# Grouped attentions: scores and crosses as three rounded passes instead of one full f32 product

**Trace summary.** The page is one execution under the profiler, slowest core; times in us unless marked ns, Lnnn a source line. Parts: engine busy times, 40 slices in busy tenths (PEclk is TensorE's granted clock), DMA queues, the critical chain, the costliest instruction groups (busy, mean ns, idle before and its releaser), DMA issues. The chain is left out here.

```text
span 1301.4 us, 30899 instructions
## 1 busy us (share of the span) xinstructions
PE 1216.3 (93%) x13076; PEld 894.7 (69%) x13076; DVE 788.1 (61%) x1467; ACT 560.5 (43%) x988; POOL 379.2 (29%) x325
## 2 busy tenths in 40 slices
PE   6999998989999999999999999999998978998988
PEld 3469995558987678788867766677774445676545
DVE  5765556764346683633347666999557566864762
ACT  3632233675555663443333342232423464542651
POOL 0155302116741100555530004554103225422100
PEclk9999999999999999999999999999999999999999
DMA  4000003019007001000038053000036412200000
GB/s 129 4 3 4 4 4 111 22 54 194 1 1 219 2 3 32 6 1 1 1 111 230 2 161 112 2 2 2 2 139 183 124 35 60 55 21 33 2 1 33
DMA packets 81048, 68.39 MB, mean 53 GB/s; under 512 B 24968, under 2 KB 76880, under 8 KB 80784
## 3 DMA queue, kind: packets, MB, share of 16 engines
q1 hardware_dynamic: 78096, 63.63, 17.4%
q0 software_dynamic: 768, 2.10, 0.5%
q10 hardware_dynamic: 2048, 0.70, 0.2%
HBM read 53.82 MB, written 8.39 MB: 48 GB/s over the span
## 5 line engine op out<-in xcount | busy, mean ns | idle before, releaser
L2034 PE MATMUL ps<-rounded 128*128 128x512 f32 x384 | 91.2, 393 | 2.0 <-POOL rounded L2067 1.0
L1767 PE MATMUL ps<-fixed 128*128 128x512 bf16 x367 | 90.7, 389 | 1.8 <-PEq L78 1.8
L2034 PEld LDWEIGHTS ps<-rounded 128*128 128x128 f32 x384 | 70.9, 188 | 20.3 <-POOL rounded L2067 5.4
L1328 PE MATMUL ps<-rounded 128*128 128x512 f32 x288 | 70.9, 399 | 0.4 <-DVE rounded L1382 0.3
L1328 PEld LDWEIGHTS ps<-rounded 128*128 128x128 f32 x288 | 53.1, 188 | 13.6 <-issue 2.0
L1767 PEld LDWEIGHTS ps<-fixed 128*128 128x128 bf16 x367 | 35.4, 100 | 39.1 <-issue 7.7
L2067 POOL TENSOR_TENSOR rounded<-weights,rounded 128x256 fp32r<-128x256 f32 x32 | 23.6, 757 | 130.8 <-ACT rounded L2085 130.8
L1419 POOL TENSOR_TENSOR fixed<-fixed,cross 128x1024 f32<-128x1024 f32 x16 | 38.0, 2373 | 80.0 <-DVE cross L1360 79.9
L2174 DVE TENSOR_TENSOR work<-work,ps 128x512 f32<-128x512 f32 x32 | 22.0, 688 | 62.0 <-ACT work L2102 59.9
L1708 POOL TENSOR_TENSOR work<-weights,work 64x512 f32<-64x512 f32 x32 | 41.2, 1286 | 55.2 <-DMA work<-work 29.1
L1955 DVE SCALAR_TENSOR_TENSOR fixed<-ps,work,fixed 128x256 f32<-128x256 f32 x64 | 27.8, 479 | 46.7 <-PE ps L1858 46.6
(11 more groups left out here) (518 smaller groups left out, 2998.0 us busy)
## 6 DMA issues: line engine op xcount, KB each, us to landing
weights<-in_L_ffn_masksT SPq DMA_DIRECT2D x32, 256.0 KB, 6.3
weights<-in_L_ffn_fc_w SPq DMA_DIRECT2D x16, 256.0 KB
weights<-in_L_xattn_Wq SPq DMA_DIRECT2D x2, 2048.0 KB, 9.6
weights<-in_L_xattn_WoT SPq DMA_DIRECT2D x2, 2048.0 KB, 11.4
work<-work SPq DMA_DIRECT2D x64, 64.0 KB, 2.0
sorted_in<-work SPq DMA_DIRECT2D x1, 3072.0 KB, 14.6
work<-sorted_in SPq DMA_DIRECT2D x12, 256.0 KB, 3.0
sorted_out<-work SPq DMA_DIRECT2D x12, 256.0 KB, 2.2
```

The costliest lines, as they stand in the source:

```text
L1328: last = nc.tensor.matmul(ps[:, a, :], m[:, u % 2, c, a, :], of[:, c, half * BANK:(half + 1) * BANK], start=c == 0 and n == 0, stop=c == K ...
L1767: k.nc.tensor.matmul(k.ps[:, bank, :], k.ident16, k.causal, start=True, stop=True)
L2034: last = nc.tensor.matmul(ps[:, 2 * (n % 2) + i, :], a[:, q % 2, i, c, :], b[:, c, half * BANK:(half + 1) * BANK], start=c == 0 and part = ...
```

**Old kernel.**

| what | us |
|---|---|
| median of 3 runs (lowest, highest) | 1305.03 (1302.13, 1307.4) |
| the profiled execution: its time, its span | 1303.15, 1301.4 |
| PE busy in the span | 1216.3 (93%) |
| DVE, ACT, POOL busy | 788.1, 560.5, 379.2 |
| `scores`, L373, PE busy, both stages | 36.3 (256 records) |
| `cross`, L395, PE busy, both stages | 22.8 (256 records) |
| `top`, L525, DVE, 32 of 1225 ns | 39.2 |
| `lift`, L336, ACT: 32 of 576 ns; DVE: 32 of 693 ns | 18.4; 22.2 |
| `query`, L483, ACT, 16 of 585 ns | 9.4 |
| `spread`, L453, POOL, 16 of 1044 ns | 16.7 |

**Computes.**

```python
# x: (16, 64, 256), ctx_512: (16, 64, 64); 32 query heads of 8, 8 key heads of 8
qh = q.reshape(b, s, KVH, G, D).transpose(0, 2, 3, 1, 4)
kh = k.reshape(b, s, KVH, D).transpose(0, 2, 1, 3)
vh = v.reshape(b, s, KVH, D).transpose(0, 2, 1, 3)
scores = jnp.einsum('bkgsd,bktd->bkgst', qh, kh) * scale
attn = jax.nn.softmax(scores, axis=-1) / DROPOUT
out = jnp.einsum('bkgst,bktd->bkgsd', attn, vh)
```

**Change tried.** Keys and queries are each held twice, as a rounded part (`top`, type fp32r) and what the rounding left (`rest`). Each f32 product of `scores` and `cross` becomes three rounded ones, added up in PSUM. ACT makes the rounded keys and queries, DVE subtracts to make the rests, and POOL spreads both parts of the keys. Three of the four lifts of a tile go to ACT, one stays on DVE. PE now waits for `rested` where it waited for `queried`.

```diff
-    def lift(eng, copy, s, j, half):
+    def lift(eng, copy, s, j, own):
         eng.wait_ge(s["topped"], j + 1)
-        for low in lows[2 * half:2 * half + 2]:
-            copy(qa[low, j % 3, ...], bc(ps[low, 6, 0:D], 1, 2)).then_inc(s["lifted"], 1)
+        for low in lows[own]:
+            copy(qa_top[low, j % 3, ...], bc(ps[low, 6, 0:D], 1, 2)).then_inc(s["lifted"], 1)
...
+    passes = ((qa_top, kb_top), (qa_rest, kb_top), (qa_top, kb_rest))
...
             def scores(j, gp):
-                pe.wait_ge(s["queried"], j + 1)
-                pe.wait_ge(s["keyed"], j + 1)
+                pe.wait_ge(s["rested"], j + 1)
+                pe.wait_ge(s["keyed"], 2 * j + 2)
...
+                    for n, (qa, kb) in enumerate(passes):
+                        for half in range(2):   # 64 rows each, start=n == 0, stop=n == 2
...
             def tops(j):
                 pe.wait_ge(s["maxed"], 2 * j + 2)
-                pe.wait_ge(s["queried"], min(j + 2, NT))
+                pe.wait_ge(s["rested"], min(j + 2, NT))
...
             def cross(j, b):
+                for n, (qa, kb) in enumerate(passes):
+                    for r, rows in enumerate(groups):   # 32 rows each
...
         gpsimd:
             def spread(j):
+                pool.wait_ge(s["k_rest"], 1 if j < 2 else 2)
+                for kb, keys in ((kb_top, keys_top), (kb_rest, keys_rest)):
+                    nc.gpsimd.tensor_tensor(kb[...], bc(keys[...], 2, 4), bc(mask, 3, SEQ), ALU.mult)
...
         scalar:
+            for own in early:
+                nc.scalar.copy(keys_top[:, :, own, :], w.keys[:, :, own, :]).then_inc(s["k_top"], 1)
...
-                    lift(act, nc.scalar.copy, s, t, 0)
+                    lift(act, nc.scalar.copy, s, t, slice(0, 3))
...
         vector:
+            def rest_of_query(j):
+                dve.wait_ge(s["queried"], j + 1)
+                nc.vector.tensor_tensor(qa_rest[...], ps[:, 6, :], qa_top[...], ALU.subtract).then_inc(s["rested"], 1)
...
+            for n, own in enumerate(early):
+                dve.wait_ge(s["k_top"], n + 1)
+                nc.vector.tensor_tensor(keys_rest[:, :, own, :], w.keys[...], keys_top[...], ALU.subtract)
             nc.vector.tensor_scalar(minus, k.ident, -1.0, None, ALU.mult)
+            rest_of_query(0)
             for t in range(NT + 2):
...
                 if t < NT:
                     top(t, 1)
+                if t + 1 < NT:
+                    rest_of_query(t + 1)
                 if t >= 2 and t % 2:
                     front((t - 3) // 2)
                 if t < NT:
-                    lift(dve, nc.vector.tensor_copy, s, t, 1)
+                    lift(dve, nc.vector.tensor_copy, s, t, slice(3, 4))
```

More of the change, by code:

```diff
@@ L315, in stage_gqa @@
     mask = w.gmask.rearrange("p (b n) -> p b n", b=2)
-    kb = k.work.take(BATCH, 4, SEQ)
+    kb_top, kb_rest = k.rounded.take(BATCH, 4, SEQ, dt=F32R), k.rounded.take(BATCH, 4, SEQ, dt=F32R)
+    keys_top, keys_rest = k.rounded.take(2, NT, SEQ, dt=F32R), k.work.take(2, NT, SEQ)
     hp = k.work.take(3, GQA_G, 4, 32)
     minus = k.work.take(P)
-    qa = k.work.take(3, 2, GQA_G, SEQ)
+    qa_top, qa_rest = k.rounded.take(3, 2, GQA_G, SEQ, dt=F32R), k.rounded.take(3, 2, GQA_G, SEQ, dt=F32R)
+    passes = ((qa_top, kb_top), (qa_rest, kb_top), (qa_top, kb_rest))
+    early = (slice(0, 2), slice(2, NT))
     vb = k.work.take(BATCH, 4, 2, 16)
@@ L331, in out_bank @@
         return ps[:, 7, :].rearrange("p (g n e) -> p g n e", n=GQA_KV, e=16)
-    def lift(eng, copy, s, j, half):
+    def lift(eng, copy, s, j, own):
         eng.wait_ge(s["topped"], j + 1)
-        for low in lows[2 * half:2 * half + 2]:
-            copy(qa[low, j % 3, :, :, :].rearrange("p b g q -> p b (g q)"), bc(ps[low, 6, 0:D], 1, 2)).then_inc(s["lifted"], 1)
+        for low in lows[own]:
+            copy(qa_top[low, j % 3, :, :, :].rearrange("p b g q -> p b (g q)"), bc(ps[low, 6, 0:D], 1, 2)).then_inc(s["lifted"], 1)
     def padded(copy, s, j):
@@ L346, in pull @@
              ps[:, 7, :].rearrange("p (b g q) -> p b g q", b=2, g=GQA_G)).then_inc(s["pulled"], 1)
-    with k.stage("hzero", "hzero0", "padded0", "padded", "minus", "keyed", "vzero", "vones", "vals", "asked", "queried", "scored", "maxed", "topped", "lifted",
+    with k.stage("k_top", "k_rest", "rested", "hzero", "hzero0", "padded0", "padded", "minus", "keyed", "vzero", "vones", "vals", "asked", "queried", "scored", "maxed", "topped", "lifted",
                  "crossed", "expd", "pv", "pulled", "home", "rsum", "normed", "added", *NORM_SEMS) as (block, s):
@@ L353, in ask @@
                 if j:
-                    pe.wait_ge(s["queried"], j)
+                    pe.wait_ge(s["rested"], j)
                     pe.wait_ge(s["padded"], j)
@@ L369, in scores @@
                 for b in range(2):
[L370 to L376, removed]
+                    for n, (qa, kb) in enumerate(passes):
+                        for half in range(2):
+                            rows = slice(64 * half, 64 * half + 64)
+                            by_pair = ps[:, half, :].rearrange("p (r b x) -> p r b x", r=2, b=2)
+                            last = nc.tensor.matmul(by_pair[:, :, b, :],
+                                                    qa[rows, j % 3, b, 2 * gp:2 * gp + 2, :].rearrange("p g q -> p (g q)"),
+                                                    kb[rows, 2 * j + b, :, :].rearrange("p n t -> p (n t)"),
+                                                    start=n == 0, stop=n == 2, tile_position=(64 * half, 0))
                 last.then_inc(s["scored"], 1)
@@ L392, in cross @@
                     pe.wait_ge(s["expd"], 2 * j + b)
[L393 to L398, removed]
+                for n, (qa, kb) in enumerate(passes):
+                    for r, rows in enumerate(groups):
+                        pair = r % 2
+                        last = nc.tensor.matmul(ps[:, 2 + r, b * D:(b + 1) * D],
+                                                kb[rows, 2 * j + b, 2 * pair:2 * pair + 2, :].rearrange("p n t -> p (n t)"),
+                                                qa[rows, j % 3, b, :, :].rearrange("p g q -> p (g q)"),
+                                                start=n == 0, stop=n == 2, tile_position=(32 * r, 0))
                 last.then_inc(s["crossed"], 1)
@@ L452, in spread @@
             def spread(j):
-                nc.gpsimd.tensor_tensor(kb[:, 2 * j:2 * j + 2, :, :], bc(w.keys[:, :, j, :], 2, 4), bc(mask, 3, SEQ),
-                                        ALU.mult).then_inc(s["keyed"], 1)
+                pool.wait_ge(s["k_rest"], 1 if j < 2 else 2)
+                for kb, keys in ((kb_top, keys_top), (kb_rest, keys_rest)):
+                    nc.gpsimd.tensor_tensor(kb[:, 2 * j:2 * j + 2, :, :], bc(keys[:, :, j, :], 2, 4), bc(mask, 3, SEQ),
+                                            ALU.mult).then_inc(s["keyed"], 1)
             nc.gpsimd.memset(hp[:, 1:3, :, :, :], 0.0).then_inc(s["hzero"], 1)
@@ L464, in _ @@
             pool.wait_ge(s["vzero"], 1)
-            pool.wait_ge(s["keyed"], 2)
+            pool.wait_ge(s["keyed"], 4)
             for g in range(2):
@@ L482, in query @@
                     act.wait_ge(s["crossed"], 2 * j - 4)
-                nc.scalar.copy(qa[:, j % 3, :, :, :].rearrange("p b g q -> p g b q"),
+                nc.scalar.copy(qa_top[:, j % 3, :, :, :].rearrange("p b g q -> p g b q"),
                                ps[:, 6, :].rearrange("p (g b q) -> p g b q", g=GQA_G, b=2)).then_inc(s["queried"], 1)
@@ L491, in exps @@
                                      ps[:, 2:6, b * D:(b + 1) * D], ACT.Exp, scale=scale).then_inc(s["expd"], 1)
+            act.wait_ge(w.sem, w.loaded)
+            for own in early:
+                nc.scalar.copy(keys_top[:, :, own, :], w.keys[:, :, own, :]).then_inc(s["k_top"], 1)
             query(0)
@@ L526, in top @@
                                         ALU.max).then_inc(s["maxed"], 1)
+            def rest_of_query(j):
+                dve.wait_ge(s["queried"], j + 1)
+                nc.vector.tensor_tensor(qa_rest[:, j % 3, :, :, :].rearrange("p b g q -> p g b q"),
+                                        ps[:, 6, :].rearrange("p (g b q) -> p g b q", g=GQA_G, b=2),
+                                        qa_top[:, j % 3, :, :, :].rearrange("p b g q -> p g b q"), ALU.subtract).then_inc(s["rested"], 1)
             def finish(j):
@@ L543, in _ @@
             nc.vector.tensor_copy(hp[:, 0, :, :, 4:20], k.h[:, 0, :].rearrange("p (g r d) -> p g r d", g=GQA_G, r=4)).then_inc(s["padded0"], 1)
+            dve.wait_ge(w.sem, w.loaded)
+            for n, own in enumerate(early):
+                dve.wait_ge(s["k_top"], n + 1)
+                nc.vector.tensor_tensor(keys_rest[:, :, own, :], w.keys[:, :, own, :], keys_top[:, :, own, :], ALU.subtract).then_inc(s["k_rest"], 1)
             nc.vector.tensor_scalar(minus, k.ident, -1.0, None, ALU.mult).then_inc(s["minus"], 1)
+            rest_of_query(0)
```

(2 more changed lines are left out.)

**Effect.** Change in run time: +0.81%.

The changed kernel takes 1313.86 us (median of 11 runs, 1307.94 to 1318.26), the kernel before in the same rounds 1302.13 us (11 runs, 1297.41 to 1307.40). The ratio is 1.0081, with a 95% interval of 1.0067 to 1.0096: slower by about 10.5 us by the ratio (the medians differ by 11.7). The profiled executions have spans of 1312.4 and 1301.4 us, and mean granted clocks of 0.982 and 0.992.

The account below looks back on a forecast made before the run. The prediction took a ring of waits over ACT and DVE, about 7.0 us a tile against 6.63, to bound the grouped stages. Tiles 2.4, second tile 0.7, start 0.7 and last tiles 0.2 gave 4 us a stage, 8 in all: 1313 us, range 1303 to 1319.

Parts of the forecast that it names:

- Ring and start together: Both grouped stages: longer tiles, the start and the last tiles together add 4 us a stage, 8 for both.
- PE sets the tile before, but barely: Grouped stages before the change: PE sets the 6.63 us tile; DVE ends `top` 0.37 us before the next `tops`.
- The ring, about 7.0 us: From `tops` through three ACT lifts, `cross`, `bring`, `finish`, `top` and the subtraction to `tops`: about 7.0 us against 6.63.
- The sum over the tiles, 0.4 us in six of them, 2.4 a stage: Six full tiles of each grouped stage each take 0.4 us longer, 2.4 us a stage.
- The second tile, 0.7 for a lift and the subtraction: The tile before the six full ones, with a table load ahead of `query` on ACT, gains both: 0.7 us.
- Start 0.7, last tiles 0.2: Each grouped stage: first tile and start, keys split before POOL can spread them, add about 0.7 us; last tiles 0.2.
- PE saves 0.9 us a tile: Rounded products on PE: 0.25 to 0.35 us less per `scores`, 0.1 to 0.2 per `cross`, about 0.9 a tile.
- The shorter `scores` hides behind the ring: Grouped stages: the time PE saves in `scores` does not shorten the tile, which waits through ACT and DVE.

**Why the prediction was right.**

It said 1313 us, 1303 to 1319, most likely slower by over 0.5%; measured were 1313.86 us and a ratio of 1.0081. The direction, the ring and its length held. That the sum came so close is largely luck: the prediction added 8 us to a median of 1305 us, and the loss was 10.5 us on a median of 1302.13. Ring and start together were put at 8 us and cost 5.1, and a second cost nearly as large, 4.2 us of clock, was missed.

**The main cause.** In the two grouped stages the change puts two things into one ring of waits over ACT and DVE. The ring runs from `tops` (PE hands over the negated row maxima) over the lifts (copies of them) and the pull of the result on ACT to `bring` (PE turns the result back), and over `finish` and `top` (row maxima of the next tile) on DVE to the next `tops`. Added are a third lift on ACT, ahead of the pull that releases `bring`, and the subtraction of the query's rest on DVE, ahead of `tops`. The ring takes 6.93 us a tile where PE's list had set 6.63. With the lifts shared two and two again, and nothing else undone, the kernel took 1302.50 us, 1.0002 of before; with the subtraction left out, 1302.12 us, 0.9995. Undoing either one alone gives back the loss, within the 0.2% that these ratios are sure to. Of the 9.3 us that the two stages lost in the profile, 4.3 are the ring directly and 0.8 the two starts. The other 4.2 are the granted clock, which falls to 1.2 GHz in the third tiles and in the tails behind PE's longer pauses: with these filled by products that nobody reads, the changed kernel took 1304.83 us (1.0026), and its third tiles and tails were 4.2 us shorter. Filling the pauses of the kernel before left its stages at the same 144.2 us.

**PE sets the tile before, but barely.** Nearly right: DVE had 0.37 us of room at `tops`, and the new ring ended above PE's list. But the old tile was not PE's list alone. In a steady tile PE waited 0.19 us for the first row maxima of DVE before it could start its second half of `scores`:

```profile
240.36 1.13 PE L373 MATMUL ps<-work 64*128 64x256 f32 x8 [0.19 <-DVE work L525]
```

**The ring, about 7.0 us.** Right in size, 6.93, with one link named wrongly. The prediction had `bring` wait for `cross`, 0.5 us behind the lifts. It waits for ACT's pull, 0.59 us, which stands behind the lifts in ACT's list. In the changed kernel `cross` ends with the pull; with only one of the three passes `cross` ended 0.17 us before it, and `bring` still started only 0.05 us behind the pull, in a tile of 6.92 us. `finish` up to `top` was put at 1.35 and took 1.19, since in the kernel before `top` was also waiting for `scores`. The two errors nearly cancel.

**The sum over the tiles, 0.4 us in six of them, 2.4 a stage.** Too large. It is 0.30 us in five (tiles 3 to 7), 1.5 a stage, once the clock is out of it. The eighth needs no subtraction and lost nothing (6.28 against 6.33 us).

**The second tile, 0.7 for a lift and the subtraction.** Right in size: 6.72 to 7.38 us, 0.66. But nearly all of it is the lift. With the lifts shared two and two the tile fell to 6.78 us, with the subtraction left out only to 7.24. There the first exponential is late behind ACT's table load, and PE's second `cross` and its product with the values stand ahead of `tops` and wait for that exponential. Without the subtraction `tops` starts 0.45 us behind the start of that product, as in the kernel before.

**Start 0.7, last tiles 0.2.** Too large: the start lost 0.43 and 0.36 us, the eighth tile nothing. In all the ring and the start were put at 8 us for both stages and measure 5.1.

**PE saves 0.9 us a tile.** Mis-sized. From the start of `scores` to the next product it was 1.07 us and is 0.91, and for `cross` 0.65 and 0.56, so 0.5 us a tile. Three rounded products take 85% of the time of a full one in this trace. The Trainium skill says in "FP8 and Floating Point Precision", TensorE Precision Notes, that a true f32 product makes four passes through the array; three of four passes would make `scores` 0.80 us, an estimate from that page, and this trace has 0.91.

**The shorter `scores` hides behind the ring.** Right: with only one of the three passes, `scores` at 0.50 us, the tile still took 6.92 us.

**The clock.** This was not in the sum at all. The profile of before showed PE busy 5.41 of the 7 us ahead of the third tile at a granted clock of 1.00. After the change it was busy 4.34 us there, as its products are faster and the exponential that it waits for comes later, and the clock fell to 1.2 GHz in the third tile and the tail: in the first stage 7.85 us for 6.93 and 19.9 for 18.0, in the second 7.76 for 6.92 and 14.19 for 13.64. That stretch is not all of it: with the subtraction left out it looks the same and the clock stayed, and what differed was the wait for the subtraction ahead of the first `tops`. So the ring's pauses cost the clock, but which of them decides in which tile was not tested pause by pause. The Trainium skill has the two levels, and that the array's clock follows how busy PE has been, in "TensorE: Matmul & The Clock Gate", What's actually happening; by that the trace agrees, with less PE work in the stretch ahead of the lower clock. Whoever forecasts longer pauses of PE has to ask for the clock behind them.

**What to carry to other kernels.**

When a change takes a little work off the engine that sets the pace and gives some to the others, add up every ring of waits through the other engines with the new links in it, and ask of each engine's list what stands behind the new work: here it was a pull that had nothing to do with the lifts. Two additions can each be free with the other undone, and together set the pace. And making PE faster where something else sets the pace only lengthens its pauses, which can cost it its clock; look at the granted clock of the stretch behind each pause, and fill the pauses if it falls.

**What the runs showed of the hardware.**

- The granted clock fell without a long pause. In the 7 us ahead of the dip in the third tile PE was busy 4.34 us, and its longest pause between products was 1.58 us. With the subtraction left out the pause was 1.59 us and the clock stayed, after 3 us ahead of the first `tops` in which PE was busy 2.91 us and not 2.20. Ahead of the tail's first `cross` the pause was 1.46 us and the clock fell; in the kernel before it was 1.21 us and the clock stayed.
- The mean granted clock was lower with more pauses of PE: 0.992 in the profiled run before, 0.982 after the change, 0.966 with one of three passes, and 0.995 with the pauses filled. It is not PE's work alone: with the lifts shared two and two PE does the same products as after the change, and the clock was 0.987.
- A lift of 4 rows by 512 costs ACT 0.58 us and DVE 0.70, as rounded or as plain copies alike (576 and 693 ns before, 576 and 696 after). A full 128 rows by 512 cost ACT 0.585. For copies of this length the number of them sets ACT's price, not the rows.
